# Local attention layers: the mask added on VectorE, row sums taken by ScalarE's accumulator

### What is the reference?

```python
for i in range(DEPTH):            # 6; 16 heads of 64, windows of 32 tokens
    x = attn_layer(shift_tokens(x), Wqkv[i], ...) + x
    x = ffn_layer(shift_tokens(x), ...) + x

# in attn_layer: q, k normalized and rotated, then per window of 32 queries
bk2, bv2 = look(bk), look(bv)     # the window before and its own: 64 keys
mask = (it < jb) | (it > jb + w) | (jb == -1)
sim = einsum('bhwie,bhwje->bhwij', bq, bk2) * QK_SCALE
sim = where(mask, -finfo.max, sim)
attn = softmax(sim, -1)
out = einsum('bhwij,bhwje->bhwie', attn, bv2)
```

### What does the change do?

The mask is no longer written by TensorE: its score products start their groups themselves. VectorE adds the scores in PSUM and the mask (bf16 in SBUF) into a new SBUF tile `ms`, waits for that, and reduces `ms` to the maxima. ScalarE reads `ms` for the exponentials and writes their sums through `accum_out`. VectorE's reduction for the sums is gone, and TensorE's next scores wait for the addition instead of the exponentials.

```diff
@@ TensorE, score
                 if n:
-                    pe.wait_ge(s["probs"], n)
-                for c in range(2):
-                    pe.matmul(psS[:, c, 0:P], identb[:], masks[:, int(t > 0)], start=True, stop=False, skip_group_check=True)
-
+                    pe.wait_ge(s["masked"], n)
                 for far, a, odd, c in np.ndindex(2, 2, 2, 2):
...
-                                   start=False, stop=True, skip_group_check=True)
+                                   start=True, stop=True, skip_group_check=True)
@@ ScalarE, exponentials
+                if n >= 2:
+                    act.wait_ge(s["rz"], n - 1)
                 for c, f in np.ndindex(2, 2):
                     keys = slice(f * KW, (f + 1) * KW)
-                    e = act.activation(pr[:, n % PR, c, keys], psS[:, c, keys], ACT.Exp, bias=nmax[:, n % 2, c, f:f + 1])
+                    e = act.activation(pr[:, n % PR, c, keys], ms[:, n % 2, c, keys], ACT.Exp, bias=nmax[:, n % 2, c, f:f + 1],
+                                       accum_out=zs[:, n % 2, c, f:f + 1])
                 e.then_inc(s["probs"], 1)
@@ VectorE
-                dve.tensor_reduce(nmax[:, n % 2], psS[:, :, 0:P].rearrange("p c (f k) -> p c f k", f=2),
+                T, u, t, b = place(n)
+                mask = masks[:, int(t > 0)].rearrange("p (a k) -> p a k", a=1).broadcast_to([P, 2, P])
+                dve.tensor_tensor(ms[:, n % 2], psS[:, :, 0:P], mask, ALU.add).then_inc(s["masked"], 1)
+                dve.wait_ge(s["masked"], n + 1)
+                dve.tensor_reduce(nmax[:, n % 2], ms[:, n % 2].rearrange("p c (f k) -> p c f k", f=2),
                                   AX.X, ALU.max, negate=True).then_inc(s["maxes"], 1)
 
-            def sums(n):
+            def invert(n):
                 dve.wait_ge(s["probs"], n + 1)
-                if n >= 2:
-                    dve.wait_ge(s["rz"], n - 1)
-                dve.tensor_reduce(zs[:, n % 2], pr[:, n % PR].rearrange("p c (f k) -> p c f k", f=2), AX.X, ALU.add)\
-                    .then_inc(s["zs"], 1)
-
-            def invert(n):
-                dve.wait_ge(s["zs"], n + 1)
                 if n >= 2:
                     dve.wait_ge(s["scaled"], n - 1)
                 dve.reciprocal(rz[:, n % 2], zs[:, n % 2]).then_inc(s["rz"], 1)
```

More of the change, by code:

```diff
@@ L303, in __init__ @@
         self.rot0 = tile("w_rot0", [P, WT, 2, 2 * WD])
-        self.masks, self.identb = tile("w_masks", [P, 2, P], BF16), tile("w_identb", [P, P], BF16)
+        self.masks = tile("w_masks", [P, 2, P], BF16)
         self.shift, self.last = tile("w_shift", [P, P]), tile("w_last", [P, P])
@@ L311, in loads @@
             [(self.scales[:, 0].rearrange("p j c -> p (j c)"), w["scales"][0].broadcast_to([P, 4 * WD])),
-             (self.rot0[:], w["rot"]), (self.masks[:], w["wmask"]), (self.identb[:], w["identb"]),
+             (self.rot0[:], w["rot"]), (self.masks[:], w["wmask"]),
              (self.shift[:], w["shift"]), (self.last[:], w["last"])]
@@ L323, in windowed_layers @@
     X, QK, SQUARES, ROTATE, NORMS, ADD, CLAMP, GUESS, SCALE_QK = -1, 0, 0, 0, 1, 1, 2, 3, 3
-    V, TURN_QK, SCORE, MAXIMA, EXP, SUMS, INVERT, SCALE_P = 4, 5, 7, 6, 7, 7, 8, 8
+    V, TURN_QK, SCORE, MAXIMA, EXP, INVERT, SCALE_P = 4, 5, 7, 6, 7, 8, 8
     TURN_P, WEIGH, O = 9, 9, 9
@@ L331, in windowed_layers @@
         m = Memory(nc, ctx, "w_")
-        wqkv, scales, rot0, masks, identb = held.wqkv, held.scales, held.rot0, held.masks, held.identb
+        wqkv, scales, rot0, masks = held.wqkv, held.scales, held.rot0, held.masks
         shift, last = held.shift, held.last
@@ L354, in windowed_layers @@
         nmax, zs, rz = (m.sb(n, [P, 2, 2, 2]) for n in ("nmax", "zs", "rz"))
+        ms = m.sb("ms", [P, 2, 2, P])
         pr, prT = m.sb("pr", [P, PR, 2, P]), m.sb("prT", [P, 2, 2, P])
@@ L372, in windowed_layers @@
         names = """const weights0 weights1 ffn0 ffn1 tables x_ps xsT_sb qk_full v_full squares v_sb rotated norms
-            clamped logs guess gg xgg corr rinv qk_added qk_rot qkT qkT_sb scores maxes probs zs rz scaled prT_ps prT_sb pv
+            clamped logs guess gg xgg corr rinv qk_added qk_rot qkT qkT_sb scores masked maxes probs rz scaled prT_ps prT_sb pv
             oT_sb y x1_full x1b shifted f_stats f_mv f_var f_rstd fn fnT_ps fnT_sb gate gelu up hidden y2 x2_full""".split()
@@ L812, in _ @@
                     add_y2((i - Y2) // NG)
-                if is_item(i - SUMS):
-                    sums(i - SUMS)
                 if is_tile(i - Y):
```

### Where does the old version spend its time?

How to read it: one execution, slowest core, us unless ns; L and a number is a source line. 1 busy time by engine, 2 the same in 40 slices (tenths; PEclk the granted TensorE clock), 3 DMA queues, 4 the chain that set the end, 5 groups by cost and what they waited for, 6 DMA issues and landing times. The chain is left out here.

```text
span 1403.2 us, 43244 instructions; the slowest of 8 cores (1385.5 to 1403.2 us)
## 1 busy us (share of the span) xinstructions
PE 1128.2 (80%) x16917; PEld 790.7 (56%) x16917; DVE 978.6 (70%) x2505; ACT 765.4 (55%) x1823; POOL 519.5 (37%) x891
## 2 busy tenths in 40 slices
PE   3745674679998652399999699989999999999985
PEld 1524553546655621166666267767777767777764
DVE  4368774777773095378886498778878878878851
ACT  1122221146666201177776277777778877878862
POOL 2210001011111102000000487777777877877850
PEclk9868775869999585689999699999999999999995
DMA  8142000000000000533320311222122122121100
GB/s 237 52 76 46 1 1 2 18 3 5 4 4 4 20 0 1 140 94 105 123 73 27 121 37 33 78 62 72 38 58 82 29 65 79 31 60 33 33 25 10
DMA packets 51205, 69.53 MB, mean 50 GB/s; under 512 B 12656, under 2 KB 42874, under 8 KB 50060
## 3 DMA queue, kind: packets, MB, share of 16 engines
q1 hardware_dynamic: 45436, 53.82, 13.7%
q10 hardware_dynamic: 5568, 12.95, 3.2%
HBM read 46.58 MB, written 4.13 MB: 36 GB/s over the span
## 5 line engine op out<-in xcount | busy, mean ns | idle before, releaser
L845 POOL TENSOR_TENSOR w_turned<-w_tc,w_tsn 128x512 f32<-128x512 f32 x120 | 152.8, 1273 | 8.4 <-DVE w_tsn L720 8.2
L457 PE MATMUL w_psQK<-w_wqkv,w_xsT 128*128 128x512 f32 x240 | 128.8, 619 | 9.7 <-DVE w_tsn L720 9.0
L1412 ACT ACTIVATE a_prT<-a_psE 128x512 f32<-128x512 f32 (+1 forms) x192 | 101.1, 580 | 65.0 <-PE a_psE L1255 64.0
L630 ACT ACTIVATE w_pr<-w_psS,w_nmax 128x64 f32<-128x64 f32 x480 | 112.2, 317 | 43.8 <-DVE w_nmax L735 41.4
L873 POOL TENSOR_TENSOR w_qk<-w_turned,w_rn 128x512 f32<-128x512 f32 x120 | 128.1, 1067 | 8.2 <-POOL w_rn L860 0.4
L1686 DVE CUSTOM_DVE_ANT_0 c_z<-c_ps,c_bt 128x1024 f32<-128x1024 f32 x80 | 97.1, 1215 | 12.5 <-DMA c_bt<-bias 12.3
L1660 ACT ACTIVATE c_pr<-c_z,c_nmax 128x1024 f32<-128x1024 f32 x80 | 91.4, 1143 | 24.8 <-DVE c_nmax L1686 24.7
L742 DVE TENSOR_REDUCE w_zs<-w_pr 128x4 f32<-128x256 f32 x120 | 49.3, 411 | 69.8 <-ACT w_pr L630 69.8
L717 DVE TENSOR_TENSOR w_tc<-w_psQK,w_rot 128x512 f32<-128x512 f32 x120 | 81.8, 682 | 15.2 <-ACT w_sq L598 14.7
L1603 PEld LDWEIGHTS c_ps<-ident,c_pr 128*128 128x128 f32 x640 | 72.1, 146 | 35.8 <-issue 32.4
L1603 PE MATMUL c_ps<-ident,c_pr 128*128 128x128 f32 x640 | 91.8, 289 | 0.0
(11 more groups left out here) (348 smaller groups left out, 2944.5 us busy)
## 6 DMA issues: line engine op xcount, KB each, us to landing
c_bt<-bias SPq DMA_DIRECT2D x16, 768.0 KB
w_vs<-w_v SPq DMA_DIRECT2D x120, 96.0 KB, 2.1
w_wqkv<-Wqkv_dram ACTq DMA_DIRECT2D x4, 1536.0 KB, 8.0
w_vs<-w_v SPq DMA_DIRECT2D x96, 32.0 KB, 1.9
V<-x_dram SPq DMA_DIRECT2D x4, 512.0 KB, 6.6
ln_w1T<-e_w1T_dram SPq DMA_DIRECT2D x1, 2048.0 KB
ln_w<-e_w_dram SPq DMA_DIRECT2D x1, 2048.0 KB
qst<-a_rows SPq DMA_DIRECT2D x128, 2.2 KB
```

What stands on the lines that cost most here:

```text
L457: pe.matmul(psQK[:], xsT[:, WIN + t * P:WIN + (t + 1) * P], wqkv[:, b, u, 0:2 * GW], start=True, stop=True)\
L630: e = act.activation(pr[:, n % PR, c, keys], psS[:, c, keys], ACT.Exp, bias=nmax[:, n % 2, c, f:f + 1])
L845: pool.tensor_tensor(turned[:, n % 3], tc[:, n % 2].rearrange(flat), tsn[:, n % 2].rearrange(flat), ALU.add)\
L1412: act.activation(prT[:, j % 2, u, 0:width], psE[n % BANKS][:, 0:width], ACT.Exp).then_inc(s["probs"], 1)
```

### How long did it take before?

| What | Value |
|---|---|
| median of 3 runs | 1408.11 us |
| span of the profiled execution, slowest core | 1403.2 us |
| spans of the 8 cores | 1385.5 to 1403.2 us |
| first and last mask product (where the change acts) | 805.1 to 1363.4 us |
| items' rotations started between 900 and 1300 us | 83 (4.8 us each) |
| busy in 1000 to 1100 us: PE, DVE, ACT, POOL | 95.8, 80.1, 77.5, 77.7 us |
| granted TensorE clock in 1000 to 1100 us | 0.98 |

### What was predicted before the run?

The prediction took a loop between VectorE and ScalarE to close each round; four rounds add 0.75 + 3X = 1.7 us a tile, times 30 tiles 52 us, giving 1460 us, range 1423 to 1500.

### Did it help?

Slower: a run takes 2.5% more time than it did.

The changed kernel takes 1440.12 us (median of 4 runs, 1438.53 to 1442.39) against 1407.89 us before in runs beside it: a ratio of 1.025, 95% interval 1.0227 to 1.0273. It is slower, by 32 us in the medians (35 us by the ratio). Runs disturbed by a lower clock on one half of the chip or both are left out of the ratios, and the trace of such a run is read on a core of the half that was not disturbed; of one experiment, squares first, no ratio remains and its fastest run is given.

The account below looks back on a forecast made before the run.

Parts of the forecast that it names:

- a loop: Between VectorE and ScalarE: rotation, maxima, exponentials, squares, next rotation; claimed to close each round, 3.42 us in the one shown.
- the longer block of exponentials: On ScalarE: four exponentials that hand over their sums no longer overlap, 1.27 us instead of 0.94.
- the slack in the rounds: Ahead of the squares on ScalarE: only 0.11 us in the round read, a little more in another kind.
- The tightest round: The round with least slack, once a tile: forecast to grow by 0.4 us + X.
- X: On ScalarE: extra time of four exponentials that each hand over a sum, estimated at least 0.33 us.
- The round with the normalization: The round taken to have a little more slack: forecast to grow by 0.2 us + X.
- The round with the GELU: The round where ScalarE's chain was said to rule: forecast to grow by X.
- The round with the feed-forward work: The round where VectorE was said to be full with that work: forecast to grow by 0.14 us.
- TensorE: Two mask products fewer, about 0.2 us a round; said to give little back because the loop doesn't pass through them.
- The strong rival in the prediction: TensorE is the true limit, accumulator nearly free: 0.2 us off 120 rounds, about 1385 us; no chance of its own given.

Follow-up runs that it names:

- squares first: The changed kernel with ScalarE doing the squares of the new item ahead of the exponentials; fastest run 1444.96 us, no ratio.

### Why the direction was right and the size too large

The prediction was 1460 us (1423 to 1500), slower by over 2% with chance 0.77; measured were 1440.12 us, slower by 2.5%. It stood on a loop: rotation and maxima on VectorE, exponentials and squares on ScalarE, next rotation. The direction came from that loop and holds. That the total came within 20 us is in part luck: the longer block of exponentials was put too small and the slack in the rounds too small as well, and the two errors worked against each other. With the measured 0.53 us for the block the same sum would have given 2.3 us a tile, 70 us.

**Main cause.** The mask's addition went into VectorE's order with a wait of its own, 0.45 us in each of 120 rounds (1028.15 to 1028.60 in the trace after), ahead of the maxima, and the exponentials that these release were made longer, from 0.81 to 1.34 us. What the change took away, one 0.41 us sum and two TensorE products, lies beside that loop. Taking the addition out of the changed kernel, with the exponentials reading PSUM again and no mask anywhere, gave 1395.84 us, ratio 0.9923 to the kernel before instead of 1.025: it is the larger part. Taking only the accumulator reads out gave 1416.44 us, ratio 1.008. The mask's move alone, with the sums left on VectorE, costs 1.65%, the accumulators alone, with the mask left on TensorE, nothing (1.0002), both together 2.5%: VectorE's saved sum is worth something only while VectorE closes the rounds, and once both parts are in, the loop through ScalarE closes the tightest one, at 4.12 us instead of the 3.34 before, with VectorE idle for 0.68 us in it.

**The tightest round** was forecast at 0.4 us plus X, X being what the accumulators add to ScalarE, estimated at 0.33. That is +0.73; +0.78 was measured. The form was right, but X was mis-sized and incomplete. The reads cost 0.36 to 0.37 us a block, and another 0.16 to 0.17 comes from the exponentials reading SBUF instead of PSUM, which the prediction left out; 0.53 in all. The slack ahead of the squares was also larger than the 0.11 us read from the timeline: 0.24 in the round shown (0.14 in the median one), since the block lets the squares go after 0.81 us and they started 1.05 us behind its start. And it was not the loop that closed this round before, as the prediction has it: VectorE had no gap in it, the rotation stood right behind the sum, and so the sum was in what closed the round. The two paths lay about 0.2 us apart. With the mask moved and the sums left on VectorE, its gapless work made the round 3.74 us; only with the accumulators did the loop, at 4.12, become clearly the longer one.

The page "VectorE: DVE Perf Modes" of the Trainium skill, in its section on the TRN2 errata, gives ScalarE 224 cycles plus the elements for a source in SBUF and 172 for one in PSUM, at 1.2 GHz; the difference of 52 cycles makes, as an estimate from that page, 43 ns. The trace agrees by the length of the block: four exponentials got 0.16 us longer, 40 ns each. Their own records differ by less, 336 against 317 ns.

**The round with the normalization** was forecast at 0.2 us plus X, that is +0.53; it grew by 0.13. This step failed. It was taken for a round closed by the loop with little slack, but VectorE's own work filled it to 4.14 us, and the loop needed only about 3.2: the squares were done 0.67 us before the rotation, and they had started 0.30 us later than the block ahead of them asked for. The change made the loop about 1.06 us longer, of which 0.93 went into that slack. After it the loop closes this round too, at 4.27 us, the rotation starting 0.04 us behind the squares. Why VectorE was full was not looked into: a small instruction of 0.28 us took 1.07, since it stood behind a GpSimd instruction.

**The round with the GELU** was forecast at X; it grew by 0.35, of which the accumulators alone make 0.27. The part of the longer block that is missing is 0.18 us. Half of it was covered by what stood between exponentials and rotation before: the sum and the addition of the output projection held the rotation to 1.51 us behind the start of the exponentials (1021.90 to 1023.41); after, it starts 1.95 us behind it. The other half came back ahead of the maxima: VectorE no longer waited for the scores there (0.37 us in the mean of these rounds before), so that the maxima start 1.72 instead of 1.81 us behind the rotation although the addition now stands ahead of them. **The round with the feed-forward work** was forecast at +0.14 and grew by 0.03. Together a tile was forecast at +1.7 us and grew by 1.29, and 3 to 6 of the resulting 39 us, by the pair of cores compared, came back in the long rounds with weight loads.

**TensorE** was said to give little back, because the loop doesn't pass through the mask products. Half right. With the products simply left out of the kernel before, the time fell by 1.4%, yet the tightest round didn't get shorter (3.34 and 3.40 us); 15 of the 19 us gained lie in the round with the normalization, where in most tiles that small VectorE instruction came out ahead of GpSimd and fell from 1.07 to 0.28 us. With the accumulators in and the addition out, the same products were worth 0.8%, since there VectorE's maxima had waited for TensorE's scores in that round. The strong rival in the prediction, 0.2 us off each of 120 rounds because TensorE limits them, is not what the rounds show.

Open: reordering ScalarE so that the squares come ahead of the exponentials brought no gain (fastest run 1444.96 us), because the exponentials then held up an evacuation that TensorE waits for. That the tightest round can be freed of them was not shown.

### What carries over to other kernels?

In a pipeline of several engines, price an added instruction by the loop of waits that closes the round, kind of round by kind of round, and note for each how far the next longest path is behind. An instruction that stands ahead of a release on that loop costs its length plus its wait, less that slack, and a removed one that ran beside the loop pays nothing. Two halves of a change must be tried apart: here the exchange of sums for accumulators was free alone and cost 12 us beside the addition. Before crediting a gain to the work that was taken away, see in which rounds it appears, since a shift of a tenth of a microsecond between two engines can be worth more than the work.

### What did the runs show of the hardware?

- `accum_out` on an exponential of 128x64 adds an instruction recorded with 187 ns (202 ns where the exponential reads PSUM); four of them lengthened a block of four exponentials by 0.36 us, 90 ns each.
- Exponentials of 128x64 that read SBUF instead of PSUM lengthened a block of four by 0.16 us. VectorE's reduction of 128x256 didn't differ: 419 ns from PSUM, 420 from SBUF.
- A dependent pair on VectorE, with the second waiting for the first's result, started 0.45 us apart where independent instructions of that size start 0.33 us apart (1028.15 to 1028.60, and 1028.60 to 1028.93 for the next one).
- An instruction of VectorE with its inputs in SBUF, 0.28 us by itself, took 1.07 us when it started just behind a GpSimd instruction on 128x512 in SBUF (up to 1.23 in one tile), and ended 0.08 us behind GpSimd's. The same operation with its main input in PSUM stayed at 0.28 us with GpSimd at work on 128x512 beside it (kernel without the mask products, 1054.03). The page "SBUF — State Buffer" of the Trainium skill, in "SBUF: two separate sides", says that a VectorE instruction with two SBUF inputs and a GpSimd instruction that reads SBUF exclude each other from a shared port pair, and that whichever starts first has it for its whole length. The trace agrees: 1.07 us when VectorE started 0.06 us behind, 0.28 when it started 0.11 us ahead.
